# A graph network's setup reordered: count array cleared in two parts, low index rows written first, weights' products and input statistics moved, 12 columns a pair in place of 14

**Profiler page.** One profiled execution on the slowest core, in us unless ns is written; L12 is line 12 of the kernel. 1 busy time (PEld: TensorE's weight loads), 2 busy tenths in 40 slices (PEclk: granted clock), 3 DMA queues, 4 the chain that ended last, 5 costly groups with the idle time before them and its releaser, 6 DMA issues.

```text
span 2907.0 us, 54374 instructions
## 1 busy us (share of the span) xinstructions
PE 2139.3 (74%) x13722; PEld 1829.0 (63%) x13728; DVE 1547.5 (53%) x4198; ACT 936.4 (32%) x3536; POOL 1570.1 (54%) x1623
## 2 busy tenths in 40 slices
PE   2999889877666766666667663588787888887784
PEld 1444488773565665555666552578777777777774
DVE  7999774744643334333434335455555555555555
ACT  3777843322000000000000001454455554455544
POOL 0000000001777777777777763777777777777760
PEclk7999889998666666666665765555555555555555
DMA  3000000006322222222222213222222222232210
GB/s 62 0 0 0 0 1 1 0 1 209 59 59 60 58 59 58 61 58 58 58 61 58 58 47 95 78 77 77 76 88 75 76 77 76 76 88 76 64 43 23
DMA packets 184798, 163.54 MB, mean 56 GB/s; under 512 B 136958, under 2 KB 151019, under 8 KB 184747
## 3 DMA queue, kind: packets, MB, share of 16 engines
q0 software_dynamic: 51584, 107.40, 13.8%
q1 hardware_dynamic: 133163, 55.53, 7.6%
HBM read 146.00 MB, written 16.82 MB: 56 GB/s over the span
## 4 chain that ended last, share of the span: by engine, by line
POOL 35%; PE 25%; issue 17%; DVE 7%; ACT 6%; DMA 4%; PEld 4%; SPq 0%; DVEq 0%; ACTq 0%; POOLq 0%; PEldq 0%
POOL arena L571 23%; POOL arena L591 12%; PE ps L1656 7%; PE ps L1750 7%; PE ps L1592 4%; PEld ps L1592 4%; DMA arena<-tab,idx_two 3%; ACT arena L766 3%; PE ps L1751 2%; PE ps L1548 2%; PE ps L1631 1%; ACT arena L674 1%; DVE arena L1270 1%; DVE arena L817 1%; DVE arena L1363 1%
## 5 line engine op out<-in xcount | busy, mean ns | idle before, releaser
L571 POOL DMA_INDIRECT arena<-tab,idx_two x806 | 775.1, 962 | 957.1 <-issue 950.1
L591 POOL DMA_INDIRECT arena<-tab,idx_two x806 | 793.3, 984 | 290.8 <-issue 274.7
L1548 PE MATMUL ps<-arena 128*128 128x128 f32 x3224 | 684.1, 386 | 342.8 <-DMA arena<-tab,idx_two 239.8
L1548 PEld LDWEIGHTS ps<-arena 128*128 128x128 f32 x3224 | 604.1, 283 | 423.0 <-issue 422.9
L1750 PE MATMUL ps<-arena 128*128 128x128 f32 x1660 | 639.8, 489 | 99.3 <-DVE ps L1382 46.3
L969 DVE TENSOR_SCALAR arena<-wide,rel 128x256 f32<-128x256 f32 x806 | 254.2, 388 | 555.8 <-PE ps L1548 555.6
L1750 PEld LDWEIGHTS ps<-arena 128*128 128x128 f32 x1660 | 444.8, 328 | 116.5 <-issue 113.1
L1751 PEld LDWEIGHTS ps<-arena 128*128 128x128 f32 x1660 | 453.5, 333 | 0.0
L766 ACT ACTIVATE arena<-arena 128x32 f32<-128x32 f32 x1984 | 431.7, 305 | 5.5 <-PE ps L1751 3.3
L1751 PE MATMUL ps<-arena 128*128 128x4 f32 x1660 | 354.7, 284 | 0.0
L717 ACT ACTIVATE idx_two<-hidx 128x26 int32 (+1 forms) x31 | 6.8, 224 | 957.6 <-PE ps L1548 957.6
(11 more groups left out here) (234 smaller groups left out, 1765.5 us busy)
## 6 DMA issues: line engine op xcount, KB each, us to landing
arena<-tab,idx_two POOLq DMA_INDIRECT x1612, 2.5
arena<-dst_lo_row SPq DMA_DIRECT2D x31, 832.0 KB
tab<-arena SPq DMA_DIRECT2D x25, 512.0 KB, 2.6
arena<-in_edge_attr_dram SPq DMA_DIRECT2D x30, 208.0 KB, 3.8
arena<-in_dst_dram SPq DMA_DIRECT2D x4, 338.0 KB
out_dram<-X SPq DMA_DIRECT2D x2, 576.0 KB
tab<-arena SPq DMA_DIRECT2D x2, 528.0 KB, 3.7
WR<-in_L_gnn_W_rel_dram SPq DMA_DIRECT2D x1, 512.0 KB, 4.6
```

Of the source, the lines that this page charges most:

```text
L571: pool.indirect_dma_start(out=xg[:, k, :], out_offset=None, in_=tab2, in_offset=bass.IndirectOffsetOnAxis(ap=idx_two[:, s, k:k + 1], axis= ...
L591: pool.indirect_dma_start(out=xg3[s][:, k, :], out_offset=None, in_=tab3, in_offset=bass.IndirectOffsetOnAxis(ap=idx_two[:, s, k:k + 1], a ...
L1548: return pe.matmul(acc[:, bass.ds(b * P + w * P, P)], one, xg[:, k, :], start=False, stop=False, skip_group_check=True)
```

**Starting point.**

| what | before |
|---|---|
| median of 3 runs | 2906.62 us |
| the profiled execution, its span | 2909.0 us, 2907.0 us |
| PE, DVE, ACT, POOL busy | 74%, 53%, 32%, 54% of the span |
| the last write of the low rows (L451) issued, landed | 35.06 us, 43.12 us |
| `code16` (L943) begins on VectorE, 0.58 us | 43.37 us |
| `att`, `att_wide` (L951, L953) on VectorE | 0.76 us and 1.25 us, from 44.17 us |
| copies of the weights' products (L956 to L959) | 49.00 to 50.07 us |
| statistics of the input (L839, then the variance) | 50.22 to 56.52 us |
| edge products of layer 3's gathered rows (L1548, one pass over 806 tiles) | 684.1 us busy, 342.8 us idle before |
| 25 statistics (L839) alone, from 50.22 us | 4.93 us |
| first pair's product; the clearing of PSUM after the last pair (L1540) | 63.38 us; 338.18 us |
| two pairs' products on TensorE in the middle of the stage, starts | 216.14 us, 216.81 us |
| two stores of ScalarE there, starts | 221.00 us, 221.63 us |

**Task.**

```python
h = jnp.maximum(_layernorm(x), 0.0)              # 1: GCN, gated by gelu
deg = segment_sum(ones, dst); dinv = rsqrt(deg + 1)
msg = (h @ W)[row] * (dinv[row] * dinv[col])[:, None]
agg = segment_sum(msg, col) + b
x = x + a * gelu(gate)                           # a, gate = halves of agg
h = jnp.maximum(_layernorm(x), 0.0)              # 2: mean of the neighbours' rows
x = x + (h + 0.5 * segment_sum(h[src], dst) / jnp.maximum(deg, 1))
# 3: one product per relation, gathered by (edge type, source), mean, relu
# 4: attention over the edges (softmax per destination), layer norm, elu
```

**Patch.**

- The two low rows are written to DRAM ahead of the 16 small writes of block numbers, and have a semaphore of their own.
- `count` is cleared in two parts. The part beyond the staging area (13992 of 20000 float32 columns) waits only for the constants; the part under it (6008) waits for the transposes and the low rows. A square root on ScalarE goes ahead of both.
- `att` and `att_wide` are formed before VectorE's wait for the spread bases, and the weights' products go to PSUM banks 4 to 7.
- The statistics of the input are taken block by block behind VectorE's casts in the degrees' stage; their square root is taken behind ScalarE's casts.
- TensorE waits for the block numbers only after the degrees.
- W is 12, so a pair's bank has 300 columns and not 350.

```diff
--- before.py
+++ after.py
@@ -69,7 +69,7 @@
 
 
 NP = K // 2
-W = 14
+W = 12
 HI = 25
 BW = HI * P
 QUADS = (K + 3) // 4
@@ -219,6 +219,7 @@
         rows_f = [carve(G * P).rearrange("p (g e) -> p g e", e=P) for _ in range(5)]
         lo_i = carve(G * P).bitcast(I32).rearrange("p (g e) -> p g e", e=P)
         lo_b = [carve(G * P // 2).bitcast(BF).rearrange("p (g e) -> p g e", e=P) for _ in range(2)]
+        STAGED = at
 
         rel = sb("rel", [P, T])
         inb = sb("inb", [P, 2, T])
@@ -311,6 +312,7 @@
         s_t = sem("index_turned")
         s_tc = sem("index_copied")
         s_scr = sem("index_scratch_written")
+        s_lo = sem("low_rows_written")
         s_b0 = sem("block_row_loaded")
         s_pe0 = sem("weights_turned")
         slow, main = Ring("slow", sem, HK), Ring("main", sem, 2)
@@ -440,17 +442,18 @@
 
 
             sp.wait_ge(ready["index_rows"], 1)
+            for row, b in ((src_lo_row, lo_b[0]), (dst_lo_row, lo_b[1])):
+                sp.dma_start(row[0:(G - 1) * RG * P].rearrange("(g p e) -> p g e", p=RG, e=P),
+                             b[0:RG, 0:G - 1, :]).then_inc(s_lo, 16)
+                sp.dma_start(row[(G - 1) * RG * P:T * P].rearrange("(p e) -> p e", e=P),
+                             b[0:GL, G - 1, :]).then_inc(s_lo, 16)
             for g in range(G):
                 n = RG if g < G - 1 else GL
                 for w in range(2):
                     sp.dma_start(block_lin[w, g * RG:g * RG + n].rearrange("(p o) -> p o", o=1),
                                  b0_lin[0:n, g, w:w + 1]).then_inc(s_scr, 16)
-            for row, b in ((src_lo_row, lo_b[0]), (dst_lo_row, lo_b[1])):
-                sp.dma_start(row[0:(G - 1) * RG * P].rearrange("(g p e) -> p g e", p=RG, e=P),
-                             b[0:RG, 0:G - 1, :]).then_inc(s_scr, 16)
-                sp.dma_start(row[(G - 1) * RG * P:T * P].rearrange("(p e) -> p e", e=P),
-                             b[0:GL, G - 1, :]).then_inc(s_scr, 16)
-            sp.wait_ge(s_scr, 16 * (2 * G + 4))
+            sp.wait_ge(s_lo, 16 * 4)
+            sp.wait_ge(s_scr, 16 * 2 * G)
             sp.wait_ge(ready["pads_set"], 1)
             for w in range(2):
                 sp.dma_start(b0_row[0:1, :, w, 0:K], block_lin[w:w + 1, :].rearrange("o (i k) -> o i k", k=K)).then_inc(s_b0, 16)
@@ -646,16 +649,22 @@
                 act.activation(slab_sets[s][0], count[:, bass.ds(b, 1), 0:SLAB[0]].rearrange("p o d -> p (o d)"),
                                ACT.Copy).then_inc(s_sl[0], 1)
 
-            act.wait_ge(ready["index_cols"], 1)
-            act.wait_ge(s_scr, 16 * (2 * G + 4))
-            cells = count.rearrange("p b d -> p (b d)").bitcast(FP)
-            for c in range(0, HI * BW // 4, 5000):
-                act.activation(cells[:, c:c + 5000].rearrange("p (n z) -> p n z", z=500),
-                               zeros[:, 0:500].unsqueeze(1).broadcast_to([P, 10, 500]), ACT.Copy).then_inc(s_cnt0, 1)
-            group_std(0, G1, 0)
+            act.wait_ge(s_io, 7)
+            step(act.activation(total[:, :], ones[:, 0:1], ACT.Sqrt))
+
+            def zero_counts(start, stop):
+
+                n, rest = divmod(stop - start, 500)
+                act.activation(arena[:, start:start + n * 500].rearrange("p (n z) -> p n z", z=500),
+                               zeros[:, 0:500].unsqueeze(1).broadcast_to([P, n, 500]), ACT.Copy).then_inc(s_cnt0, 1)
+                act.activation(arena[:, stop - rest:stop], zeros[:, 0:rest], ACT.Copy).then_inc(s_cnt0, 1)
+            zero_counts(STAGED, ARENA)
+            act.wait_ge(s_t, 5 * G)
+            act.wait_ge(s_lo, 16 * 4)
+            zero_counts(ARENA - HI * BW // 4, STAGED)
 
             act.wait_ge(s_base, 32)
-            act.wait_ge(s_cnt0, HI * BW // 20000)
+            act.wait_ge(s_cnt0, 4)
             act.sem_inc(s_pa, NP)
 
             def load_base(i, p):
@@ -683,6 +692,7 @@
                 for s in range(2):
                     cast_for_degrees(2 * j + s, s)
             cast_for_degrees(HI - 1, 0)
+            group_std(0, G1, 0)
             act.wait_ge(ready["deg"], 1)
             step(act.activation(dinv[:, :], st[:, 4, :], ACT.Sqrt))
             mark("sqrt_deg")
@@ -922,6 +932,12 @@
             dve.wait_ge(s_base, 32)
             step(dve.tensor_copy(base_f, base_row[:, :]))
             mark("bases")
+            dve.wait_ge(s_w, W_ALL)
+            for n in range(3):
+                ts(att3[:, n, :], head[:, :], att[:, n:n + 1], None, ALU.mult)
+            for h in range(H):
+                ts(att_wide[:, h, :], ones[:, :], att3[:, 2, h:h + 1], None, ALU.mult)
+            mark("att")
             dve.wait_ge(s_bc, 1)
             c3 = code[:, :].rearrange("p (n w) -> p n w", w=2)
             h3 = hi.rearrange("p (n w) -> p n w", w=2)
@@ -943,24 +959,13 @@
             ts(code16, code[:, :], 1.0, None, ALU.subtract)
             mark("index_cols")
 
-            dve.wait_ge(s_scr, 16 * (2 * G + 4))
-
-
-            dve.wait_ge(s_w, W_ALL)
-            for n in range(3):
-                ts(att3[:, n, :], head[:, :], att[:, n:n + 1], None, ALU.mult)
-            for h in range(H):
-                ts(att_wide[:, h, :], ones[:, :], att3[:, 2, h:h + 1], None, ALU.mult)
-            mark("att")
             dve.wait_ge(s_pe0, 1)
-            step(dve.tensor_copy(WS[:, :], ps[:, 0:D]))
-            step(dve.tensor_copy(WL[:, 0:D], ps[:, BK:BK + D]))
-            step(dve.tensor_copy(WL[:, D:D + 2 * H], ps[:, 2 * BK:2 * BK + 2 * H]))
-            step(dve.tensor_copy(U[:, :, :], ps[:, 3 * BK:3 * BK + H * ED].rearrange("p (h f) -> p h f", f=ED)))
+            step(dve.tensor_copy(WS[:, :], ps[:, 4 * BK:4 * BK + D]))
+            step(dve.tensor_copy(WL[:, 0:D], ps[:, 5 * BK:5 * BK + D]))
+            step(dve.tensor_copy(WL[:, D:D + 2 * H], ps[:, 6 * BK:6 * BK + 2 * H]))
+            step(dve.tensor_copy(U[:, :, :], ps[:, 7 * BK:7 * BK + H * ED].rearrange("p (h f) -> p h f", f=ED)))
             mark("weights")
 
-            dve.wait_ge(s_x, 32)
-            group_var(0, X, G1[0])
 
             def onehots(r, n, i, k):
 
@@ -1003,10 +1008,14 @@
                 dve.wait_ge(s_su[1], b + 1)
                 dve.tensor_copy(slab_sets[s][1], count[:, bass.ds(b, 1), SLAB[0]:BW].rearrange("p o d -> p (o d)")
                                 ).then_inc(s_sl[1], 1)
+                return dve.bn_stats(bs[:, bass.ds(b, 1), :].rearrange("p o n -> p (o n)"),
+                                    X[:, bass.ds(b, 1), :].rearrange("p o d -> p (o d)"))
+            dve.wait_ge(s_x, 32)
             with dve.Fori(0, HI // 2) as j:
                 for s in range(2):
                     cast_for_degrees(2 * j + s, s)
-            cast_for_degrees(HI - 1, 0)
+            step(cast_for_degrees(HI - 1, 0))
+            stats_var(0, G1[0])
             dve.wait_ge(s_dense, 1)
             step(dve.tensor_copy(deg[:, :], small[:, 0:NB]))
             step(dve.tensor_reduce(total[:, :], deg[:, :], AX.X, ALU.add))
@@ -1511,14 +1520,13 @@
 
 
             pe.wait_ge(ready["att"], 1)
-            pe.transpose(ps[:, 0:D], WSn[:, :], ident[:, :])
-            pe.transpose(ps[:, BK:BK + D], WLn[:, :], ident[:, :])
-            pe.matmul(ps[:, 2 * BK:2 * BK + 2 * H], WLn[:, :], att3[:, 0:2, :].rearrange("p n h -> p (n h)"), start=True, stop=True)
+            pe.transpose(ps[:, 4 * BK:4 * BK + D], WSn[:, :], ident[:, :])
+            pe.transpose(ps[:, 5 * BK:5 * BK + D], WLn[:, :], ident[:, :])
+            pe.matmul(ps[:, 6 * BK:6 * BK + 2 * H], WLn[:, :], att3[:, 0:2, :].rearrange("p n h -> p (n h)"), start=True, stop=True)
             for h in range(H):
-                last = pe.matmul(ps[:, 3 * BK + h * ED:3 * BK + (h + 1) * ED], att_wide[:, h, :], WE[:, :], start=True, stop=True)
+                last = pe.matmul(ps[:, 7 * BK + h * ED:7 * BK + (h + 1) * ED], att_wide[:, h, :], WE[:, :], start=True, stop=True)
             last.then_inc(s_pe0, 1)
             pe.wait_ge(ready["weights"], 1)
-            pe.wait_ge(s_b0, 32)
 
             def load_blocks(i, half, w=0):
 
@@ -1672,6 +1680,7 @@
 
             pe.wait_ge(ready["row_degrees"], 1)
             pe.matmul(small[0:1, 32:33], total[:, :], ones[:, 0:1], start=True, stop=True).then_inc(s_tot, 1)
+            pe.wait_ge(s_b0, 32)
             fits = take_flag(pe)
             with pe.If(fits == 0):
                 add_tiles(slow, 0, 0, "count")
```

**Estimate beforehand.** The prediction took TensorE's 0.67 us a pair as the pace before and ScalarE, about 0.59 us, as the limit after. Gains of 16 + 26 - 0.5, about 42 us, gave 2865 us, between 2855 and 2877.

**After the run.** Faster: a run takes 0.94% less time than it did.

The changed kernel takes 2879.84 us (2879.52 to 2881.29), and the ratio to the kernel before is 0.9906 (0.9894 to 0.9919): about 27 us less, where 42 were forecast. The profiled execution's span is 2877.7 us against 2907.0.

The account below looks back on a forecast made before the run.

Parts of the forecast that it names:

- The setup: Ahead of the first pair's product: clearing the count array leaves the path, VectorE sets the start; about 16 us earlier.
- The statistics: Degrees' stage: about 0.2 us a block goes into VectorE's slack beside ScalarE's cast; 0.5 us put there for the tail.
- The 12 columns: Stage of the pairs: ScalarE becomes the limit at about 0.59 us; 0.065 us less for each of 403 pairs, 26 us.
- A lost head start of VectorE: Stage of the pairs, rival raised after the result: pairs start without some five ready quads of one-hots; no chance given.
- TensorE's lower granted clock: Stage of the pairs, rival raised after the result: clock 0.85 against 1.00 ate the gain; no chance given.
- pairs might span more than 12 destinations: Dense sums: counts do not fit, both fall back on gathers, some 4800 us; chance 2%.

**Why the prediction was partly right and where it failed.**

The forecast was 2865 us; the kernel took 2879.84, a ratio of 0.9906 (0.9894 to 0.9919). The direction was right, and the gain was about 27 us and not 42. The main cause: ScalarE's stores paced the pairs already before the change, and 12 columns shortened the mean distance of two stores only from 0.678 to 0.651 us, which is 11.2 us over the stage of the pairs and not the 26 forecast. The earlier start of the pairs gave 15.6 us, as forecast.

**The setup: right.** It was forecast that the first pair's product would come about 16 us earlier, since the clearing of the count array would leave the path and VectorE would go straight from the weights' copies to the one-hots. It came at 47.78 us and not at 63.38, 15.6 us earlier, and the one-hots began at 46.27 us where about 45.5 were forecast. The low rows had landed by 31.96 us and the clearing was over at 37.3, where 34 and 40 were forecast; neither was on the path. With the new setup and 14 columns a pair the first layer's sums ended 16.5 us earlier.

**The statistics: right but for 0.5 us.** A cost of 0.5 us was forecast behind the degrees; from the clearing of PSUM to the end of the first sums the two kernels differ by 0.04 us. Cast and statistics of VectorE, 1.025 + 0.287 us a block, fit beside ScalarE's cast of 1.468 us.

**The 12 columns: mis-sized, 11.2 us and not 26.** The step that failed is the rate of ScalarE. The prediction took TensorE's 0.67 us a pair as the limit before, saw ScalarE just below it at 0.63 us a store, and let ScalarE set the new limit at about 0.59. It booked 0.065 us less a pair, without a working; its two limits differ by 0.08. The 0.63 us was the distance of two stores in a clean stretch inside a chunk (a chunk is one round of the loop, 13 pairs), each of 0.47 us; the 0.49 us put beside it is the mean of all stores. Over all 403 stores the mean distance was 0.678 us. TensorE by itself took 8.45 us for a chunk in the first three, in which it never had to wait for a free bank; 31 of these are 262 us, and the stage took 274.8: ScalarE was the limit already. So the change gained only what it took off ScalarE, 0.678 - 0.651 = 0.027 us a pair, 403 x 0.027 = 11 us.

Three things make up the 0.651. First, a floor. With the column in a register, the next store starts 0.165 us after the end of the store before, but not until a chain of register instructions that began with that store is through, 0.60 us after its start. The chain holds the load of the column, about 0.275 us. So ScalarE's idle time between stores did not stay, as the prediction had it, but grew in 11 of 13 pairs from 0.164 to 0.174 us in the mean. The clean stretch reached 0.60 us, near the forecast's 0.59, and with 12 columns 277 of the 402 distances were set by the chain and not by the store, against 58 with 14 columns before. Second, in two pairs of each chunk of 13 the chain took 0.70 and 0.92 us, however long the store was; that adds 0.03 us to the mean. Third, a store's length hangs on the byte column at which it begins: with 12 columns 0.42 us at columns 0 to 4 of 8, and 0.47 to 0.52 at columns 5 to 7, where 147 of the 403 stores fall; that adds 0.02 us.

The variants bear this out. With all columns rounded down to a multiple of 8 every store took 0.42 us and the stage 255.9 us; with 5 added to them the stores took 0.497 us and the stage 276.1. With the stores at one fixed column the register's load fell away, the gap went to about 0.10 us, and at column 0 the stage took 229.2 us with TensorE busy throughout. That is TensorE's own rate at 300 columns, 0.569 us a pair; the forecast of 0.58 for it was near, but ScalarE kept the kernel from reaching it.

The Trainium skill, "Perfetto Trace Analysis", section "DVE / Act Engine Instruction (TENSOR_ADD, Activation, etc)", says that the profiled window of such an instruction holds its execution and write but neither the decoding nor the wait on semaphores. The traces agree that a pair's price is more than the shown length: 0.449 us of store stood in 0.651 us a pair, and it is this gap that the forecast read from two rows. On the stores' lengths the Trainium skill, "SBUF — State Buffer", section "Specifications (TRN2)", says that SBUF has cachelines of 16 bytes and that each cross to a new line pays a penalty. The measurement decides against reading it so here: of two stores of 12 bytes a row whose columns lie 8 apart, at least one must cross a line of 16 in every row, yet columns 0 and 8 of 16 both took 0.42 to 0.43 us.

**The rivals.** A lost head start of VectorE did not cost anything: with the new setup and 14 columns the stage took 274.4 us against 274.8. Nor did TensorE's lower granted clock, 0.85 from 100 to 250 us where it had been 1.00: pairs whose bank was free still began 0.58 to 0.59 us apart, as they did at 1.00 with the stores at column 0. That pairs might span more than 12 destinations did not happen: the degrees' stage went into the dense sums as before.

Open stays what makes the stores at columns 5 to 7 of 8 slow, and why the chain of the eighth pair is 0.09 us longer than that of its neighbours. The register's load and the arithmetic instruction ahead of each store were only ever removed together, so their shares are read from the traces and were not tried apart.

**What to carry to other kernels.**

The pace of a loop on an engine is start to start over whole rounds, wraps of the loop included, and not the distance of two rows in a clean stretch. Length plus gap times the count fills the stage for every engine that works once a round, so it names no limit; a gap that never grows to wait for the other engine does, and so does a stage that follows when only this engine's length is changed. A busy share does not settle it: TensorE was busy for 98% of the time before (146.8 of 150 us) and VectorE for 92% (138.5), and ScalarE with 72% (108.2) set the pace. For stores at a column from a register, price the load and the alignment of the column beside the elements: here they were worth 34 us of a 264 us stage together, three times what a seventh fewer columns brought. Look too for the floor under a store: below about 0.435 us a shorter one gained nothing here, as the instructions between two stores took 0.60 us.

**What the hardware showed that was not expected.**

- A ScalarE store of 128 x 300 bytes in rows of 12 takes 0.42 us or up to 0.52 us, by the row's first column modulo 8; in rows of 14 the lengths ran from 0.46 to 0.57 us by the column modulo 16. In both kernels the stores at one column modulo 16 agreed to within 0.02 us, all 403 of them.
- TensorE's products with a pair's one-hots, which are read with a stride of four elements, kept their rate at a lower clock. In the kernel before, from 63 to 70 us, the granted clock was 0.53, near the lower level of 1.2 GHz, and pairs began 0.68 us apart (64.03 and 64.71 us). At a clock of 1.00 (2.4 GHz), around 216 us, they began 0.67 us apart.
- The granted clock was 1.00 from 100 to 250 us with 14 columns, before and with the new setup, and with the stores at a fixed column. It was 0.80 to 0.85 in the three kernels with 12 columns and the column in a register, in which TensorE waited longer for ScalarE's stores: from 60 to 300 us they ended 18.0 to 28.4 us of its products' idle time, against 3.8 us in the kernel before.
- A store whose column comes from a register has a floor of 0.60 us from start to start, with a register load of about 0.275 us in it, though the store itself takes 0.42 us. At a fixed column the next store, where it did not have to wait for TensorE, started 0.09 us after the end of the one before, against 0.165 us with the register.
